# Writing the loop over four images out in the program

## The diff under test

On the path with bounded logits the body of the loop is a Python function that is called four times while the program is built, with the numbers 0 to 3 as constants; the instructions of an image then stand four times in the program, one image behind the other. Buffers get the image number in their names. The path with the running maximum keeps its loop in the program. Barriers, stages and their order stay as they were.

```diff
-        def image_loop(bounded_logits):
-            suffix = '' if bounded_logits else '_m'
-            with nc.Fori(0, NIMG) as b:
-                contextual_attention(nc, sem, chain_of, newton_rsqrt, X, ps, ident, ones, mm, mmT, left, right, first, first_bytes, suffix)
-                clear_all()
...
-                route_to_experts(b, suffix)
+        def one_image(bounded_logits, b, suffix):
+            contextual_attention(nc, sem, chain_of, newton_rsqrt, X, ps, ident, ones, mm, mmT, left, right, first, first_bytes, suffix)
+            clear_all()
...
+            route_to_experts(b, suffix)
 
         flag = nc.values_load(bounded[0:1, 0:1], min_val=0, max_val=P)
         with nc.If(flag >= P):
-            image_loop(True)
+            for b in range(NIMG):
+                one_image(True, b, f"_{b}")
         with nc.Else():
-            image_loop(False)
+            with nc.Fori(0, NIMG) as b:
+                one_image(False, b, "_m")
 
         experts(nc, sem, ps, ident, poolT, X, t_d, sel_d, w1, w2, out)
```

More of the change, by code:

```diff
@@ new lines, in one_image, with sbb @@
+        def one_image(bounded_logits, b, suffix):
+            contextual_attention(nc, sem, chain_of, newton_rsqrt, X, ps, ident, ones, mm, mmT, left, right, first, first_bytes, suffix)
+            clear_all()
+            with ExitStack() as big:
+                def sbb(name, shape, dt=f32):
+                    return big.enter_context(nc.sbuf_tensor(name + suffix, shape, dt))
+                V = sbb("V", [P, NT, P])
+                ring = sbb("ring", [P, PBUFS if bounded_logits else QUAD, H * BANK])
+                xnT = ring[:, 0:2, :].rearrange("p a n -> p (a n)")
+                tok = ring[:, 2:4, :].rearrange("p a (j c) -> p (a j) c", c=P)
+                with ExitStack() as parts:
+                    base = nc.sbuf_base
+                    khi, klo, qhi, qlo = [parts.enter_context(nc.sbuf_tensor(n + suffix, [P, TOK], f32r)) for n in ("khi", "klo", "qhi", "qlo")]
+                    normalize_and_project(tok, xnT, khi, klo, qhi, qlo, V, suffix)
+                    if bounded_logits:
+                        heads = nc.alloc_sbuf_tensor_at("heads_over_qhi" + suffix, [P, TOK], f32, offset=base + 2 * 4 * TOK)
+                        inverse = nc.alloc_sbuf_tensor_at("inverse_over_qlo" + suffix, [P, TOK], f32, offset=base + 3 * 4 * TOK)
+                        self_attention(nc, sem, X, ps, ones, wp, bp, khi, klo, qhi, qlo, V, ring, heads, inverse, z_d, zi_d, suffix)
@@ L613, in image_loop @@
                         clear_all()
-                route_to_experts(b, suffix)
+                if not bounded_logits:
+                    self_attention_with_maximum(nc, sem, clear_all, X, ps, ident, wq, bq, wk, bk, wp, bp, xnT, V)
+                    clear_all()
+            route_to_experts(b, suffix)
         flag = nc.values_load(bounded[0:1, 0:1], min_val=0, max_val=P)
         with nc.If(flag >= P):
-            image_loop(True)
+            for b in range(NIMG):
+                one_image(True, b, f"_{b}")
@@ L1072, in self_attention_with_maximum, with self_attention @@
             clear_all()
-def self_attention(nc, sem, X, ps, ones, wp, bp, khi, klo, qhi, qlo, V, PR, heads, inverse, z_d, zi_d):
+def self_attention(nc, sem, X, ps, ones, wp, bp, khi, klo, qhi, qlo, V, PR, heads, inverse, z_d, zi_d, suffix):
     with ExitStack() as tmp:
         def sbt(name, shape, dt=f32):
-            return tmp.enter_context(nc.sbuf_tensor(name, shape, dt))
+            return tmp.enter_context(nc.sbuf_tensor(name + suffix, shape, dt))
         S = sbt("S", [P, 2, H * BANK])
```

## The computation

```python
# x: (4, 128, 64, 64)
x = x + contextual_attention(group_norm(x), mask)     # 3x3 patches of the half-size image, softmax, patches pasted back
t = to_tokens(x)                                      # (4, 4096, 128)
qkv = layer_norm(t) @ W_qkv + b_qkv                   # 4 heads of 32
att = softmax(q @ k.T / sqrt(128))                    # 4096 x 4096 for each head
t = t + (att @ v) @ W_proj + b_proj
probs = softmax(layer_norm(t) @ gate_w.T + gate_b, axis=tokens)   # 64 experts
topv, topi = top_k(probs over tokens, 8)
pooled = sum_k(t_normed[topi] * topv)                 # each expert sees its 8 tokens pooled
h = gelu(concat(pooled, 1) @ weight1)
t = t + scatter_add(concat(h, 1) @ weight2 * topv, topi)
x = from_tokens(t)
```

## The kernel as it stood

| | |
|---|---|
| time, median of 3 runs | 3394.1 us (3393.44 to 3394.42) |
| profiled execution, its own time | 3392.37 us |
| its span | 3390.6 us |
| instructions | 60487 |
| TensorE (PE) busy | 3044.8 us, 90% of the span |
| VectorE (DVE) busy | 2604.7 us, 77% |
| ScalarE (ACT) busy | 2444.8 us, 72% |
| GpSimd (POOL) busy | 232.2 us, 7% |
| mean granted TensorE clock | 0.937 of full speed |

### Profiler output for the unedited kernel

How to read it: one execution, slowest core, us unless ns; L and a number is a source line. 1 busy time by engine, 2 the same in 40 slices (tenths; PEclk the granted TensorE clock), 3 DMA queues, 4 the chain that set the end, 5 groups by cost and what they waited for, 6 DMA issues and landing times. The chain is left out here.

```text
span 3390.6 us, 60487 instructions
## 1 busy us (share of the span) xinstructions
PE 3044.8 (90%) x25663; PEld 1388.6 (41%) x25663; DVE 2604.7 (77%) x2621; ACT 2444.8 (72%) x2990; POOL 232.2 (7%) x323
## 2 busy tenths in 40 slices
PE   5789999995978999997878999999688999999678
PEld 4643333334834333333654333333473433333345
DVE  4847998996657989988574899899675789989823
ACT  3329999994417999996534999998541999999520
POOL 1000000000000000000000000000000000000000
PEclk9899999996988999998788999999698999999779
DMA  0004565551002555553000555554100345555389
GB/s 29 0 1 107 126 129 116 123 126 63 1 0 63 116 122 126 118 127 103 14 0 13 114 128 120 121 127 104 63 1 0 85 112 127 122 121 123 85 299 361
DMA packets 66032, 325.12 MB, mean 96 GB/s; under 512 B 15488, under 2 KB 15904, under 8 KB 34512
## 3 DMA queue, kind: packets, MB, share of 16 engines
q0 software_dynamic: 36608, 251.67, 33.5%
q1 hardware_dynamic: 27984, 60.97, 5.3%
q10 hardware_dynamic: 1152, 8.39, 0.6%
HBM read 64.69 MB, written 21.43 MB: 25 GB/s over the span
## 5 line engine op out<-in xcount | busy, mean ns | idle before, releaser
L1256 DVE TENSOR_TENSOR S<-S,ring 128x2048 f32<-128x2048 f32 x736 | 1686.8, 2292 | 208.0 <-ACT ring L1235 157.5
L1235 ACT ACTIVATE ring<-ps 128x1536 f32<-128x1536 f32 x1024 | 1483.4, 1449 | 0.0
L1168 PE MATMUL ps<-ring,V 128*32 128x512 f32 x8192 | 1085.3, 606 | 12.4 <-DVE inverse_over_qlo L1264 12.4
L1233 ACT ACTIVATE ring<-ps 128x512 f32<-128x512 f32 x1024 | 612.3, 598 | 69.6 <-PE ps L1157 67.5
L1157 PEld LDWEIGHTS ps<-qhi,khi 32*128 32x128 f32 x4096 | 197.4, 183 | 877.0 <-ACT ring L1233 815.0
L1157 PE MATMUL ps<-qhi,khi 32*128 32x512 f32 x4096 | 522.0, 499 | 20.4 <-ACT ring L1233 12.1
L1157 PE MATMUL ps<-qlo,khi 32*128 32x512 f32 x4096 | 416.8, 394 | 0.0
L1157 PE MATMUL ps<-qhi,klo 32*128 32x512 f32 x4096 | 414.8, 393 | 0.0
L1168 PEld LDWEIGHTS ps<-ring,V 128*32 128x32 f32 x8192 | 165.8, 108 | 400.0 <-issue 360.2
L1142 POOL DMA_DIRECT2D M<-ring x192 | 161.3, 840 | 1450.9 <-ACT ring L1235 767.8
L1157 PEld LDWEIGHTS ps<-qlo,khi 32*128 32x128 f32 x4096 | 201.3, 185 | 40.0
(11 more groups left out here) (256 smaller groups left out, 2495.5 us busy)
## 6 DMA issues: line engine op xcount, KB each, us to landing
M<-ring POOLq DMA_DIRECT2D x224, 1024.0 KB, 7.3
W<-in_L_ffn_weight_dram POOLq DMA_DIRECT2D x16, 1024.0 KB, 10.4
W<-in_L_ffn_weight_dram SPq DMA_DIRECT2D x16, 1024.0 KB, 15.8
X<-in_x_dram SPq DMA_DIRECT2D x20, 512.0 KB, 5.4
t_scratch<-X SPq DMA_DIRECT2D x4, 2048.0 KB, 7.7
inverse_over_qlo<-zi_scratch SPq DMA_DIRECT2D x112, 64.0 KB, 4.7
tin<-t_scratch SPq DMA_DIRECT2D x3, 2048.0 KB, 12.5
out_dram<-tin ACTq DMA_DIRECT2D x6, 1024.0 KB, 6.6
```

The lines of the kernel that those rows point to most:

```text
L1168: last = nc.tensor.matmul(ps[h * D:(h + 1) * D, 7, :], V[:, kt, h * D:(h + 1) * D], PR[:, t % PBUFS, h * BANK:(h + 1) * BANK], start=(kt = ...
L1233: nc.scalar.activation(PR[:, t % PBUFS, 0:BANK], ps[:, 0, :], ACT.Exp, scale=SCALE1).then_inc(sem("exp_done"), 1)
L1235: nc.scalar.activation(PR[:, t % PBUFS, BANK:H * BANK], ps[:, s:s + 3, :].rearrange("p a n -> p (a n)"), ACT.Exp, scale=SCALE1).then_inc(s ...
L1256: nc.vector.tensor_tensor(dst, dst, PR[:, t % PBUFS, :], ALU.add).then_inc(sem("tile_added"), 1)
```

## Measured

The kernel needs nearly the same time, 0.27% less.

| | before | after |
|---|---|---|
| time, median of 13 runs | 3394.1 us (3392.42 to 3396.02) | 3385.33 us (3382.65 to 3387.87) |
| ratio to before | | 0.9973, 95% interval 0.9965 to 0.9982 |
| profiled execution, its own time | 3392.37 us | 3385.6 us |
| its span | 3390.6 us | 3383.9 us |
| instructions | 60487 | 60370 |

The kernel is 8.8 us faster by the medians; the interval of the ratio allows 6.1 to 11.9 us. The traced execution of before lies 1.7 us under its median, so the two traces differ by 6.8 us.

The account below looks back on a forecast made before the run. The prediction put the idle gap at each loop turn on the whole kernel's path; three turns of 3.7 us, 11 us, leave it: 3394 - 11 = 3383 us, range 3378 to 3391.

Parts of the forecast that it names:

- the turn of the loop: Between images: gap 5.04 us less 1.32 us for a straight barrier gives 3.7 us; three turns removed, 11 us.
- The gap between images: From the copy to poolT to the next image's first matmul: 5.04 us, every engine standing at the barrier.
- Writing the code out loads no more of it: Instruction queues: 4.09 MB for 60487 instructions, so every pass already loads its code anew; four written-out copies load as much.
- the rival that was priced at 3427 us: Straight-line code loads later: four stage starts in three images wait 3.7 us each, 44 us more; chance of slower 0.06.
- The exit, from the last image to the experts: Leaving the loop after the fourth image, 4.93 us; gain 0 to 2 us, as the jump over the other path stays.
- The work in the images stays the same: Inside the four images: same work, instruction for instruction, and all waits unchanged.
- the clock as a smaller loss: TensorE's granted clock, 0.937 on average, gives some of the saved idle time back; no size given.

## Afterwards

### Why the prediction held in its cause, and which term was too large

The prediction named what costs, the turn of the loop, and where it stands, though not the instruction in it; the measured 3385.33 us lies in its range of 3378 to 3391. Its sum was 3383: it took the 11 us that leave the path for the 11 us that leave the total. Point by point:

- **The gap between images lies on the path of the whole kernel.** This held. Before, it took 5.04, 4.99 and 4.97 us from one image's last copy to the next image's first matmul; with the images written out it takes 1.31 to 1.32 us.
- **A turn is worth the gap less a straight barrier, 3.7 us, and three turns 11 us.** This held in the trace: the three gaps shrank by 11.1 us together. The main cause of the shorter time is that the jump back to the start of the loop is gone. TensorE's taken branch took 3.42 to 3.52 us each time, 10.4 us for the three, against 79 ns for the one that isn't taken. VectorE and ScalarE stood still after theirs as well, for 2.9 to 3.5 us, so TensorE was only the last of three. The Trainium skill, in "Advanced Engine Details and Errata" under "Control Flow Timing", gives about 108 ns for a compare-and-branch; the branches not taken here, 67 to 95 ns on TensorE's queue, come under it, and the taken ones are some forty times as long as those.
- **That it is the taken branch, and not the loop's arithmetic or the numbers in registers, is shown.** With a loop of a single pass round each written-out image, so that all loop ends and register numbers are there and nothing jumps back, the gap was 1.66 us and the time 3385.71 us. With two images in each of two passes the gap was 1.34 us inside a pass and 5.38 us at the one turn left.
- **That it is code loading is what the rows point to.** In the gap before, the only packets are of instruction code, three of them; in the gap after there are none. GpSimd, with 323 instructions in the whole execution, shows both cases at the turn of a loop: with one image in a pass it went on 0.2 to 0.3 us after its branch, and with two images in a pass, the same branch and five packets, only after 3.95 us, with nothing else in the profile that it waited for. And a jump without any loop costs the same: without the path with the running maximum in the program, there is nothing to jump over after the last image, the exit fell from 5.42 to 1.45 us, and the time to 3380.48 us. The same page of the Trainium skill, under "ISA Cache", speaks of lines of 16 KB or 256 instructions; the trace agrees with that size for one queue, 3.34 MB in 204 packets, 16.4 KB each; those of the other are half as large, 0.61 MB in 74. A taken branch of TensorE whose target is near was not tried, and how the 3.5 us divide between the packets and the rest isn't shown.
- **Writing the code out loads no more of it.** This held, 3.95 MB after and 4.09 before, and the rival that was priced at 3427 us, late loading at each stage of the later images, didn't appear: the images after the first take 794.0 us each in the changed kernel and 793.7 to 794.0 before. A boundary in straight code with a packet in it was seen once, without the other path in the program: it took 1.62 us against 1.31.
- **The exit, from the last image to the experts, would give 0 to 2 us.** This missed in its sign: the exit took 4.93 us before and 5.42 and 5.79 us in two traces of the changed kernel. The jump over the other path stays. It became longer where more code is moved: until TensorE's branch was done, three packets in the kernel before and five in both traces of the changed one, and GpSimd went on 0.7 us after its branch before and only 4.2 and 4.4 us after it in the changed kernel. Two other runs agree: 4.95 us with three packets where two images stood in a pass, 5.60 us with five where each image had a loop of one pass. No run took the further packets away alone, so that they cause the longer exit is not shown.
- **The work in the images stays the same, their waits too, so that the whole 11 us reach the end.** This is the term that was too large. The median fell by 8.8 us, with an interval of 6.1 to 11.9. In the first trace of the changed kernel the gaps gave 11.1 us, the images took back 3.0 (2.6 of them in the first one), the exit 0.5 and the experts 0.8, which leaves 6.8; in the second the images took back 0.4, the exit 0.9 and the experts 2.9, which leaves 6.9. Beside the loop's own bookkeeping, the instructions in those images and experts changed in one point, against the prediction's "instruction for instruction": ScalarE's ACT_TABLE_LOAD of 1.28 us at the head of each image (L845) is gone. Before, ScalarE waited 4.19 us for VectorE soon after, so this wasn't on the path there. What differs between executions is where TensorE's clock is at its lower level: 0.53 of full speed on average in the first image from 137 to 159 us in one trace and 0.61 in the other, and closing matmuls of up to 1061 ns in the second trace where the longest took 697 before. The prediction had named the clock as a smaller loss but gave it no time. As the 11 us lie within the interval, the shortfall is not proven to be a lasting one.

### What to carry to other kernels

Read a loop turn in the trace as the gap at the boundary less the gap at a barrier in straight code, and look at the branch on the queue of the engine with the longest program: here 3.45 us of a 3.7 us turn stood in that one row. On the other engines the branch stays short in the rows, and the wait stands ahead of their next instruction, so look there too. The same row finds the price of an If whose other path is long, and it is paid where the taken path ends; dropping that path here was worth another 4.9 us. Microseconds that leave such a gap don't all show at the end of a single execution: 13 runs of the changed kernel lay between 3382.65 and 3387.87 us, further apart than one turn costs, so several traces are needed before a few microseconds are put down to a stage.

### What the runs showed that was not expected

After the routing stage TensorE's clock comes back some way into the next image, and how early differs between two executions of the same program. In that stage it was granted 0.50 of full speed (820 to 840 us, before), the lower of its two levels, 1.2 GHz. Three windows of 24 us, each from just before the last copy of the first image, before, after, and in the second trace of the changed kernel:

```profile
840.00:864.00 24.00, 18.56 (x62) 0.76 0.01 3
```

```profile
842.60:866.60 24.00, 22.38 (x102) 0.90 0.00 1
```

```profile
840.00:864.00 24.00, 22.38 (x93) 0.83 0.00 0
```

TensorE is busy 3.8 us longer in both windows of the changed kernel, and the gap in them is the same, 1.32 us. Yet it is granted 0.90 of full speed in one and 0.83 in the other, in place of 0.76. The first reciprocal of the second image, in the same order:

```profile
870.96 0.16 DVE L706 RECIPROCAL rz<-zs 128x1 f32<-128x1 f32 x1 [2.77 <-ACT e L888]
```

```profile
868.49 0.16 DVE L706 RECIPROCAL rz<-zs 128x1 f32<-128x1 f32 x1 [2.08 <-ACT e L888]
```

```profile
867.34 0.16 DVE L706 RECIPROCAL rz<-zs 128x1 f32<-128x1 f32 x1 [2.92 <-ACT e L888]
```

The copy to poolT before it ended at 840.75, 843.36 and 840.74. So by this reciprocal the lead over the turn had grown to 5.1 us in the first trace of the changed kernel, from the 3.7 of the gap, and in the second it was 3.6. The further 1.4 us go with the clock of that execution and not with the shorter gap, which both have. At the end of that image the lead was 3.8 us in both traces, and 3.4 us for each of the two that follow (the copy to poolT starts at 840.48, 1639.56, 2438.26 and 3237.02 before, at 843.09, 1638.32, 2433.61 and 3228.94 in the first trace after, and at 840.47, 1635.73, 2431.04 and 3226.36 in the second). The early return of the clock was worth 1.4 us for a while and next to nothing at the end of the image.

A page of the Trainium skill, "TensorE: Matmul & The Clock Gate", in its part on the clock gate, has idle time bring the clock down and sustained work bring it up; the three windows agree in direction, with both shorter gaps at a higher mean clock than the longer one. The routing stage doesn't fit so plainly: TensorE counts as busy for 18.02 of its 20 us there, at 0.50.
